# Two-layer graph attention on one core: the second scaled half of the values behind the low parts, and the mask copies ahead of the second high part

## The chip, the cores and the metric

The kernel runs on one core of a Trainium2 chip. The time is device microseconds (us) for one launch over 16 graphs, from several runs; smaller is better. TensorE multiplies matrices, VectorE (DVE in the profile), ScalarE (ACT) and GpSimd (POOL) work on tiles in SBUF, the first two also in the PSUM banks that TensorE writes, and SyncE (SP) issues the transfers.

## The reference, cut to what matters

```
h = max(layernorm(x), 0)
x = x + layer0(h, adj)            # 8 heads of 32: scores leaky_relu(a_src_i + a_dst_j + b), softmax over
                                  # the neighbours j of i, then relu(att @ (h W_proj))
h = max(layernorm(x), 0)
x = x + layer1(adj, h)            # adj or identity; 4 heads of 128, elu, then 1 head of 256
x: (16, 512, 256) float32, adj: (16, 512, 512) int32 of 0 and 1
```

## The kernel before

The 16 graphs go through a software pipeline. A **joint** is one turn of it: it works on three graphs at once, the second layer of graph `nb` ("b"; its last attention is "c"), the first layer's attention of graph `na` ("a"), and the preparation of graph `nx` (normalise, project, split its values, transpose its mask). Each engine has its own `joint` function that writes out by hand the order of that engine's instructions; an engine runs them strictly in that order, and semaphores join the engines. There are 18 joints; the first three and last three are written out, twelve run in a loop of two. `nx` and `nb` are both present in 14 of them; the first two have no `nb`, the last two no `nx`.

The end of a joint prepares the first layer's values of `nx`. The projected features lie in two PSUM banks, `a_o[0]` and `a_o[1]`, a half (two blocks of 128 nodes) in each. On VectorE `values0` multiplies a half by the gates out of PSUM into `V0` (L670), and then, both operands in SBUF, by a second gate into the other plane of `V0` (L678): the "scaled values". V0 is held as three bf16 parts in `PARTS`, so that a bf16 matmul keeps float32's digits: the high part (ScalarE, `high_parts`, L441, one instruction for each half), the rest V0 minus high (GpSimd's `rest` for half 0, L326; VectorE's `rest` for half 1, L687), the middle part (ScalarE, `middle_parts`, L446) and the low part (GpSimd's `low_part` for half 0, L331; VectorE's for half 1, L692). `rest_store` in a row is the rest, `v_store` is V0. TensorE's `all_lows` (L1036, two calls of 24 matmuls) at the start of the next joint needs both low parts.

Between these stand: `h_transposed("b")` on ScalarE (L411), the high part of the transposed features of `na` for the second layer, two halves, out of banks `b_m` and `b_g`; `h_low` on VectorE (L707), their low parts (PSUM minus the SBUF high part, into `GT_low`), which TensorE's `score_rows("b")` (L941) and `project1` (L949 to L951) need; `mask_transposed` on ScalarE (L434), which copies the transposed mask from PSUM to `MASKT` and frees the banks `a_m` and `a_g`; `final(n, (b,))` on VectorE (L750, L752, L794), the last step of the second layer for block b of graph `nb`; `bounds("b")` (L631 to L645); `no_edges` (L805, NOEDGE from MASKT) and `diagonal` (L814, L816). The next joint starts with `statistics("a")` on VectorE and, on GpSimd, `x1b` (L361), which waits for the transfer of the output of the graph before. Later `lonely` (L714) releases GpSimd's `x_and_mean` (L336).

Of the kernel before, what the change touches and what calls it, by code (L numbers as in the profile page):

```python
# [39 lines left out]
def started(n, k=0):  # L40

    return not (isinstance(n, int) and n == 0 and k == 0)


def gnn_kernel(nc, x, adj, w_proj, w_att, b_att, w1, att_src1, att_dst1, b1, w2, att_src2, att_dst2, b2, out):
# [19 lines left out]
    with ExitStack() as ctx:  # L65
# [6 lines left out]
        def bank(name, full, free):  # L72
            return Bank(ctx.enter_context(nc.psum_tensor(name, [P, 512], F32)),
                        signal(name + "_full", full), signal(name + "_free", free))
# [3 lines left out]
        a_o = [bank("a_o0", 3, 7), bank("a_o1", 3, 7)]  # L78
# [315 lines left out]
        def _(act):  # L394
# [36 lines left out]
            def mask_transposed(n):  # L431
                for half, (bk, use) in enumerate(((a_m, 5), (a_g, 1))):
                    act.wait_ge(bk.full.sem, bk.full.after(n, use))
                    act.activation(MASKT[:, 2 * half:2 * half + 2, :],  # L434
                                   bk.t[:].bitcast(BF16).rearrange("p (b i) -> p b i", b=2),
                                   ACT.Copy).then_inc(bk.free.sem, 1)

            def high_parts(n, half):
                act.wait_ge(s_u.sem, s_u.after(n, half + 1))
                b = slice(2 * half, 2 * half + 2)  # L440
                act.activation(PARTS[:, 0, b], V0[:, b], ACT.Copy).then_inc(s_hi.sem, 1)  # L441

            def middle_parts(n, half):
                act.wait_ge(s_rest[half].sem, s_rest[half].after(n, 1))
                b = slice(2 * half, 2 * half + 2)
                act.activation(PARTS[:, 1, b], REST[:, b], ACT.Copy).then_inc(s_mid.sem, 1)  # L446
# [30 lines left out]
            def mean_row(n):  # L477
                act.wait_ge(a_m.full.sem, a_m.full.after(n, 6))
                act.activation(RM[:], a_m.t[:, 0:D], ACT.Relu, scale=1.0 / N).then_inc(a_m.free.sem, 1)
# [20 lines left out]
            def joint(nb, pb, na, pa, nx, px):  # L500
                A, Bt, NX = na is not None, nb is not None, nx is not None
                if Bt:
                    if not started(nb):
                        act.wait_ge(wb_in.sem, wb_in.after(0, 16 * 8))
                        act.wait_ge(cst_b.sem, 2)
                    row_exps("b", nb, b_m, 2)
                if A:
                    mean_row(na)
                    signs(na, 0)
                    all_lows(na, (0, 1))  # L510
                    signs(na, 1)
                    all_lows(na, (2, 3))
                if A:
                    signs(na, 2)
                    head_sums(na, 0)
                for h in range(H1):
                    if NX and h == 2:
                        act.wait_ge(x_in[px].sem, x_in[px].after(nx, 16 - 8 * px))
                        normalize("a", nx, X[px], (0, 1))
                    if Bt and h >= 1:  # L520
                        elu_parts(nb, h - 1)
                    if A:
                        head_sums(na, h + 1)
                        signs(na, h + 3)
                    if NX and h == 2:
                        normalize("a", nx, X[px], (2, 3))
                if NX:
                    h_transposed("a", nx, 0, a_m, 1)
                if Bt:
                    elu_parts(nb, 3)  # L530
                if NX:
                    h_transposed("a", nx, 1, a_m, 2)
                if A:
                    head_sums(na, 5)
                    signs(na, 7)
                    head_sums(na, 6)
                if NX:
                    row_exps("a", nx, a_m, 3)
                if Bt:
                    row_exps("c", nb, b_m, 8)  # L540
                if Bt:
                    values2(nb, 0)
                if A:
                    head_sums(na, 7)
                if Bt:
                    values2(nb, 1)
                if A:
                    normalize("b", na, X1[pa], range(NB))
                if NX:
                    high_parts(nx, 0)  # L550
                if A:
                    h_transposed("b", na, 0, b_m, 1)
                    h_transposed("b", na, 1, b_g, 1)
                if NX:
                    high_parts(nx, 1)
                    mask_transposed(nx)
                    middle_parts(nx, 0)
                    middle_parts(nx, 1)

            joints(act, joint)  # L560

        @block.vector
        def _(dve):
# [99 lines left out]
            def values0(n, half):  # L663
                bk = a_o[half]
                if half == 0:
                    dve.tensor_copy(V0[:, :, :, 1, K0], SC["a"][:, :, 0:H0]).then_inc(s_den["a"].sem, 1)
                dve.wait_ge(bk.full.sem, bk.full.after(n, 1))
                for j in range(2):
                    b = 2 * half + j
                    ins = dve.tensor_tensor(V0[:, b, :, 1, 0:K0],  # L670
                                            bk.t[:, j * D:(j + 1) * D].rearrange("p (h c) -> p h c", h=H0),
                                            SC["a"][:, b, 0:H0].unsqueeze(2).to_broadcast([P, H0, K0]), ALU.mult)
                ins.then_inc(bk.free.sem, 1)
                dve.wait_ge(bk.free.sem, bk.free.after(n, 1))
                dve.wait_ge(s_den["a"].sem, s_den["a"].after(n, 1))
                for j in range(2):
                    b = 2 * half + j
                    ins = dve.tensor_tensor(V0[:, b, :, 0, :], V0[:, b, :, 1, :],  # L678
                                            SC["a"][:, b, LO:LO + H0].unsqueeze(2).to_broadcast([P, H0, C0]), ALU.mult)
                ins.then_inc(s_u.sem, 1)  # L680
# [23 lines left out]
            def h_low(n, k, bk):  # L704

                dve.wait_ge(s_hth.sem, s_hth.after(n, k + 1))
                dve.tensor_tensor(HT_b[1][:, k, :], bk.t[:], HT_b[0][:, k, :].bitcast(F32),  # L707
                                  ALU.subtract).then_inc(bk.free.sem, 1)
# [109 lines left out]
            def joint(nb, pb, na, pa, nx, px):  # L818
                A, Bt, NX = na is not None, nb is not None, nx is not None
# [65 lines left out]
                    gate_low("a", nx)  # L885
                if NX:
                    values0(nx, 0)
                if Bt:
                    final(nb, (1,))
                if NX:  # L890
                    values0(nx, 1)
                if A:
                    h_low(na, 0, b_m)
                    h_low(na, 1, b_g)
                if Bt:
                    final(nb, (2,))
                if NX:
# [303 lines left out]
```

## Time and profile before

| | |
|---|---|
| median of 3 runs | 1368.11 us (lowest 1367.99) |
| the profiled execution | 1368.26 us, of which the span from first to last instruction 1366.5 us |
| busy share | TensorE 87%, VectorE 83%, ScalarE 62%, GpSimd 43% |
| mean granted TensorE clock | 0.964 of full speed |

The one run at 2333.72 us stands alone and is left out of the comparisons. The busy shares say that no engine is full; a joint takes some 80 us, and the engines hand work to each other within it. So the question is at each place which wait ends last. A row names the line, the engine, what is written and read, and in square brackets the idle time of the engine before it with what ended that.

### The profile page before, as it was taken

What the parts mean: (1) busy time and instruction counts of PE and PEld (TensorE: products, weight loads), DVE (VectorE), ACT (ScalarE), POOL (GpSimd) and SP (SyncE); (2) the same over time, 40 slices, a digit from 0 to 9 for tenths busy, and PEclk for the clock granted to TensorE, in tenths of its full rate; (3) what the DMA queues carried; (4) which work ended last, traced back from release to release, by engine and by line L of the source; (5) the groups of instructions that cost most, each with busy time, mean ns of one, the idle gap of its engine ahead of it and who ended that gap; (6) DMA issues with size and microseconds to landing.
All of it is one profiled execution on the core that took longest, in us unless ns stands there. A gap on an engine that the chain in (4) does not pass through costs nothing.

```text
span 1366.5 us, 33040 instructions
## 1 busy us (share of the span) xinstructions
PE 1190.6 (87%) x12464; PEld 995.9 (73%) x12464; DVE 1133.8 (83%) x2379; ACT 851.4 (62%) x1506; POOL 591.4 (43%) x607
## 2 busy tenths in 40 slices
PE   4769988898989989899889989889898998899786
PEld 2548777686877768687677868767786876779664
DVE  5679797998979888897988989798888979888673
ACT  4646667575666856566676656667665776666321
POOL 2446344353634535363353536336363543635220
PEclk8769999999999999999999999999999999999898
DMA  5000100100100010000101011010101001000000
GB/s 165 17 31 18 32 26 8 47 18 32 33 30 19 17 48 18 32 32 11 39 18 47 17 33 33 1 48 17 48 18 31 33 2 47 2 17 2 1 16 16
DMA packets 27981, 38.25 MB, mean 28 GB/s; under 512 B 1457, under 2 KB 18993, under 8 KB 27825
## 3 DMA queue, kind: packets, MB, share of 16 engines
q1 hardware_dynamic: 27824, 36.05, 8.1%
q8 instruction: 113, 1.85, 0.6%
q14 instruction: 44, 0.35, 0.1%
HBM read 27.66 MB, written 8.39 MB: 26 GB/s over the span
## 4 chain that ended last, share of the span: by engine, by line
DVE 30%; issue 24%; POOL 23%; PE 16%; ACT 5%; DVEq 1%; POOLq 0%; DMA 0%; ACTq 0%
PE b_o L1065 5%; POOL LOWS L344 4%; DVE HIGH L730 4%; POOL rest_store L336 3%; POOL X L354 3%; POOL GLOWS L346 3%; ACT SIGN L465 3%; PE a_o L1036 3%; DVE weights L744 2%; POOL y_store L319 2%; POOL v_store L349 2%; DVE v_store L678 2%; DVE v_store L763 2%; PE b_m L941 2%; DVE NOEDGE L805 2%
## 5 line engine op out<-in xcount | busy, mean ns | idle before, releaser
L465 ACT ACTIVATE SIGN<-a_g,SC_a 128x512 bf16<-128x512 f32 x512 | 309.9, 693 | 32.3 <-PE a_g L1011 31.1
L1065 PEld LDWEIGHTS b_o<-V,weights 128*128 128x128 f32 x2048 | 243.6, 196 | 7.9 <-issue 6.4
L1065 PE MATMUL b_o<-V,weights 128*128 128x129 f32 x2048 | 246.4, 280 | 0.8 <-DVE V L719 0.6
L1049 PEld LDWEIGHTS a_o<-PARTS,HIGH 128*128 128x128 bf16 x6144 | 201.9, 98 | 42.5 <-issue 26.4
L1049 PE MATMUL a_o<-PARTS,HIGH 128*128 128x66 bf16 x6144 | 211.5, 195 | 24.4 <-DVE HIGH L730 24.4
L730 DVE TENSOR_TENSOR HIGH<-SIGN,NOEDGE 128x2048 bf16<-128x2048 bf16 x128 | 163.9, 1290 | 17.8 <-ACT SIGN L465 17.3
L744 DVE SCALAR_TENSOR_TENSOR weights<-b_g,SC_b,MASK 128x512 f32<-128x512 f32 x256 | 173.9, 740 | 0.0
L344 POOL TENSOR_TENSOR LOWS<-MS,SS 128x132 f32<-128x132 f32 x128 | 82.9, 647 | 203.8 <-ACT SS L474 203.8
L1081 PE MATMUL b_o<-V,weights 128*128 128x257 f32 x512 | 125.2, 393 | 11.2 <-DVE OUT L794 6.7
L949 PE MATMUL b_o<-W_high,GT_high 128*128 128x256 f32 (+1 forms) x384 | 127.5, 332 | 3.3 <-DVE V L719 3.3
L485 ACT ACTIVATE y_store<-b_m,b1c 128x512 f32<-128x512 f32 x64 | 44.3, 691 | 137.7 <-PE b_m L1090 68.4
L950 PE MATMUL b_o<-W_low,GT_high 128*128 128x256 f32 (+1 forms) x384 | 125.0, 325 | 0.0
L951 PE MATMUL b_o<-W_high,GT_low 128*128 128x256 f32 (+1 forms) x384 | 124.7, 325 | 0.1
L1081 PEld LDWEIGHTS b_o<-V,weights 128*128 128x128 f32 x512 | 95.4, 193 | 30.0 <-DVE OUT L794 12.6
L403 ACT ACTIVATE y_store<-X,shift_b,rstd_b 128x256 f32<-128x256 f32 x64 | 33.2, 590 | 127.1 <-DVE shift_b L624 127.1
L354 POOL TENSOR_TENSOR X<-v_store,rest_store 128x512 f32<-128x512 f32 x32 | 60.0, 1875 | 112.6 <-DVE v_store L763 112.6
L1036 PE MATMUL a_o<-PARTS,MASKT 128*128 128x264 bf16 x768 | 98.2, 283 | 9.2 <-DVE PARTS L692 9.2
L1036 PEld LDWEIGHTS a_o<-PARTS,MASKT 128*128 128x128 bf16 x768 | 72.1, 97 | 34.6 <-issue 11.9
L336 POOL TENSOR_TENSOR rest_store<-RM,none 128x1024 f32<-128x1024 f32 x16 | 43.9, 2743 | 115.7 <-DVE none L714 115.7
L941 PE MATMUL b_m<-GT_high,rows_w_high 128*33 128x512 f32 (+1 forms) x96 | 41.6, 433 | 54.4 <-DVE GT_low L707 35.9
L1011 PE MATMUL a_g<-GS_a,pick 128*128 128x512 f32 x128 | 62.2, 486 | 28.3 <-ACT SIGN L465 28.3
L949 PEld LDWEIGHTS b_o<-W_high,GT_high 128*128 128x128 f32 x384 | 74.3, 193 | 15.2 <-DVE V L719 6.8
(164 smaller groups left out, 2530.7 us busy)
## 6 DMA issues: line engine op xcount, KB each, us to landing
ADJ<-in_adj_dram SPq DMA_DIRECT2D x16, 1024.0 KB, 5.2
X<-in_x_dram SPq DMA_DIRECT2D x16, 512.0 KB, 3.8
out_dram<-OUT SPq DMA_DIRECT2D x16, 512.0 KB, 2.9
V<-in_L_gnn_W_dram SPq DMA_DIRECT2D x2, 512.0 KB, 8.5
WP<-in_L_gnn_W_proj_dram SPq DMA_DIRECT2D x1, 256.0 KB
weights<-in_L_gnn_W_att_dram SPq DMA_DIRECT2D x1, 256.0 KB
weights<-in_L_gnn_att_dst_dram SPq DMA_DIRECT2D x1, 256.0 KB, 8.9
weights<-in_L_gnn_att_src_dram SPq DMA_DIRECT2D x1, 256.0 KB, 8.5
```

Of the source, the lines that this page charges most:

```text
L344: pool.tensor_tensor(LOWS[:], MS[:, :, h], SS[h % 2][:, :, 1], ALU.subtract).then_inc(s_lows.sem, 1)
L354: pool.tensor_tensor(X1[p][:].rearrange("p b (h c) -> p h b c", c=K0)[:, h], T[:, h], XM.rearrange("p b (h c) -> p h b c", c=K0)[:, h], AL ...
L465: ins = act.activation(SIGN[h % 2][:, b, :], a_g.t[:], ACT.Sign, scale=-1.0, bias=SC["a"][:, b, LO + h:LO + h + 1])
L730: dve.tensor_tensor(HIGH[h % 2][:], SIGN[h % 2][:], NOEDGE[:], ALU.is_gt).then_inc(s_w["a"].sem, 1)
L744: ins = dve.scalar_tensor_tensor(W[q][:, b, :], b_g.t[:], SC[s][:, b, LO + hh:LO + hh + 1], MASK[p][:, b, :], ALU.max, ALU.mult)
L949: pe.matmul(out, hb, W_high[t][:, k, :], start=(k == 0), stop=False)
L950: pe.matmul(out, hb, W_low[t][:, k, :], start=False, stop=False)
L951: ins = pe.matmul(out, lb, W_high[t][:, k, :], start=False, stop=(k == nk - 1))
L1036: ins = pe.matmul(bk.t[:, 0:H0 * C0], MASKT[:, j, b * P:(b + 1) * P], PARTS[:, k, j, :, 1, :], start=(j == 0 and k == 0), stop=(j == NB - ...
L1049: ins = pe.matmul(bk.t[:, at:at + 2 * C0], HIGH[h % 2][:, j, b * P:(b + 1) * P], PARTS[:, k, j, h], start=(j == 0 and k == 0), stop=(j == ...
L1065: ins = pe.matmul(bk.t[:, at:at + F1 + 1], W[(p + h) % 2][:, j, b * P:(b + 1) * P], V1[:, j, h, :], start=(j == 0), stop=(j == NB - 1))
L1081: ins = pe.matmul(bk.t[:, 0:F2 + 1], W[(p + H1) % 2][:, j, b * P:(b + 1) * P], V2[:, j, :], start=(j == 0), stop=(j == NB - 1))
```

## The change

In VectorE's `values0` the scaled values become a function of their own, `scaled_values0`. For half 0 it is called in the old place. For half 1 it is called behind both `h_low` calls. In ScalarE's joint `mask_transposed` moves ahead of `high_parts(nx, 1)`. No instruction is added or dropped; lines below VectorE's `values0` move down by 3.

```diff
@@ ScalarE, joint
                 if NX:
+                    mask_transposed(nx)
                     high_parts(nx, 1)
-                    mask_transposed(nx)
                     middle_parts(nx, 0)
                     middle_parts(nx, 1)
@@ VectorE, values0
                 ins.then_inc(bk.free.sem, 1)
+
+            def scaled_values0(n, half):
+                bk = a_o[half]
                 dve.wait_ge(bk.free.sem, bk.free.after(n, 1))
                 dve.wait_ge(s_den["a"].sem, s_den["a"].after(n, 1))
                 for j in range(2):
@@ VectorE, joint
                 if NX:
                     values0(nx, 0)
+                    scaled_values0(nx, 0)
                 if Bt:
                     final(nb, (1,))
                 if NX:
                     values0(nx, 1)
                 if A:
                     h_low(na, 0, b_m)
                     h_low(na, 1, b_g)
+                if NX:
+                    scaled_values0(nx, 1)
                 if Bt:
                     final(nb, (2,))
```

VectorE in the end of a joint of the loop, from the second half of the values to the wait of `final(nb, (2,))`, before (L678 are the scaled values, L707 the low parts):

```order
L670 TENSOR_TENSOR v_store<-a_o,SC_a 128x8x32 [waits a_o1_full]
L670 TENSOR_TENSOR v_store<-a_o,SC_a 128x8x32
L678 TENSOR_TENSOR v_store<-v_store,SC_a 128x8x33 [waits den_col_a,a_o1_free]
L678 TENSOR_TENSOR v_store<-v_store,SC_a 128x8x33
L707 TENSOR_TENSOR GT_low<-b_m,GT_high 128x512 [waits ht_high_b]
L707 TENSOR_TENSOR GT_low<-b_g,GT_high 128x512 [waits ht_high_b]
```

and now, where the same instructions have the lines 681 and 710:

```order
L670 TENSOR_TENSOR v_store<-a_o,SC_a 128x8x32 [waits a_o1_full]
L670 TENSOR_TENSOR v_store<-a_o,SC_a 128x8x32
L710 TENSOR_TENSOR GT_low<-b_m,GT_high 128x512 [waits ht_high_b]
L710 TENSOR_TENSOR GT_low<-b_g,GT_high 128x512 [waits ht_high_b]
L681 TENSOR_TENSOR v_store<-v_store,SC_a 128x8x33 [waits den_col_a,a_o1_free]
L681 TENSOR_TENSOR v_store<-v_store,SC_a 128x8x33
```

The two low parts have moved ahead of the two scaled values. ScalarE in the end of the joint, as one piece of the difference (L441 is a high part, L434 a mask copy, L446 a middle part):

```order
 L411 ACTIVATE GT_high<-b_m 128x512 [waits b_m_full]
 L411 ACTIVATE GT_high<-b_g 128x512 [waits b_g_full]
-L441 ACTIVATE PARTS<-v_store 128x1056 [waits u_done]
 L434 ACTIVATE MASKT<-a_m 128x1024 [waits a_m_full]
 L434 ACTIVATE MASKT<-a_g 128x1024 [waits a_g_full]
+L441 ACTIVATE PARTS<-v_store 128x1056 [waits u_done]
 L446 ACTIVATE PARTS<-rest_store 128x1056 [waits rest_done0]
 L446 ACTIVATE PARTS<-rest_store 128x1056 [waits rest_done1]
```

The second high part, which waits for VectorE's scaled values, has moved behind the two mask copies.

## Rows read from the trace of the kernel before

**Rows 1.** Windows: two whole joints; length, busy by engine, TensorE clock, DMA.
```profile
491.43:572.95 81.52, 73.64 (x779) 62.25 (x779) 69.80 (x147) 53.04 (x96) 36.84 (x37) 0.98 0.09 28
572.95:652.66 79.71, 72.00 (x779) 60.64 (x779) 69.93 (x147) 53.03 (x96) 36.87 (x37) 1.00 0.09 28
```

**Rows 2.** The chain that ended last, 480 to 575 us: start, length, what.
```profile
496.23 1.20 DVE GT_low L707 x2
...
517.71 2.80 POOL rest_store L336
```

**Rows 3.** Timeline of one joint's end, all engines: start, length, instruction, idle before.
```profile
493.40 2.19 POOL L326 TENSOR_TENSOR rest_store<-v_store,PARTS 128x1056 f32<-128x1056 f32 x1 [3.79 <-ACT PARTS L441]
493.69 2.53 DVE L678 TENSOR_TENSOR v_store<-v_store,SC_a 128x264 f32<-128x264 f32 x2
493.71 0.59 ACT L411 ACTIVATE GT_high<-b_g 128x512 fp32r<-128x512 f32 x1
496.15 0.68 DVE L707 TENSOR_TENSOR GT_low<-b_m,GT_high 128x512 fp32r<-128x512 f32 x1
496.26 1.08 ACT L441 ACTIVATE PARTS<-v_store 128x1056 bf16<-128x1056 f32 x1 [1.96 <-DVE v_store L678]
...
497.25 1.01 ACT L434 ACTIVATE MASKT<-a_m 128x1024 bf16<-128x1024 bf16 x1
497.35 0.15 DVE L750 TENSOR_SCALAR den_b<-b_o 128x1 f32<-128x1 f32 x1
...
498.13 1.25 DVE L687 TENSOR_TENSOR rest_store<-v_store,PARTS 128x1056 f32<-128x1056 f32 x1
498.15 1.02 ACT L434 ACTIVATE MASKT<-a_g 128x1024 bf16<-128x1024 bf16 x1
...
499.06 2.06 ACT L446 ACTIVATE PARTS<-rest_store 128x1056 bf16<-128x1056 f32 x2
...
500.19 0.68 DVE L631 TENSOR_REDUCE top_b<-b_m 4x1 f32<-4x512 f32 x1
500.22 2.20 POOL L331 TENSOR_TENSOR PARTS<-rest_store,PARTS 128x1056 bf16<-128x1056 f32 x1 [4.63 <-ACT PARTS L446]
...
502.06 1.48 DVE L692 TENSOR_TENSOR PARTS<-rest_store,PARTS 128x1056 bf16<-128x1056 f32 x1
```

**Rows 4.** Timeline of the second joint's end, GpSimd and VectorE.
```profile
94.66 2.34 POOL L326 TENSOR_TENSOR rest_store<-v_store,PARTS 128x1056 f32<-128x1056 f32 x1 [3.79 <-ACT PARTS L441]
...
95.10 0.69 DVE L707 TENSOR_TENSOR GT_low<-b_m,GT_high 128x512 fp32r<-128x512 f32 x1 [0.16 <-ACT GT_high L411]
```

**Rows 5.** Timeline of the next joint's start, TensorE's waits among it.
```profile
503.36 2.39 POOL L361 TENSOR_TENSOR OUT<-X,b2r 128x1024 f32<-128x1024 f32 x1 [0.95 <-DMA out_dram<-OUT]
503.46 2.84 DVE L805 TENSOR_SCALAR NOEDGE<-MASKT 128x2048 bf16<-128x2048 bf16 x1
...
503.67 3.00 PE L1036 MATMUL a_o<-PARTS,MASKT 128*128 128x264 bf16 x24 [0.63 <-DVE PARTS L692]
...
510.92 0.50 PE L949 MATMUL b_o<-W_high,GT_high 128*128 128x512 f32 x1 [0.31 <-DVE V L719]
```

**Rows 6.** Timeline of the first joint's end: L805 alone and TensorE's first L1036.
```profile
34.50 0.68 DVE L805 TENSOR_SCALAR NOEDGE<-MASKT 128x2048 bf16<-128x2048 bf16 x1
34.63 5.11 PE L1036 MATMUL a_o<-PARTS,MASKT 128*128 128x264 bf16 x24 [2.76 <-DVE PARTS L692]
```

**Rows 7.** Windows of TensorE: length, busy, granted clock, DMA share, GB/s.
```profile
33.00:36.00 3.00, 1.37 (x7) 0.50 0.00 0
...
537.00:540.00 3.00, 2.71 (x12) 0.59 0.00 0
```

**Rows 8.** TensorE's timeline in the middle of two joints.
```profile
537.29 0.58 PE L1011 MATMUL a_g<-GS_a,pick 128*128 128x512 f32 x1 [1.81 <-ACT SIGN L465]
537.67 5.33 PE L1065 MATMUL b_o<-V,weights 128*128 128x129 f32 x32
...
619.05 3.73 PE L1065 MATMUL b_o<-V,weights 128*128 128x129 f32 x32
```

## The prediction

> **What bounds the kernel now.** I read the windows of whole joints first. They show a joint of 79.71 us in which TensorE is busy for 72.00 us and VectorE for 69.93 us [rows 1]; neither is full, so a saving counts only where the chain of waits passes. That chain comes next. In the joint that ends near 504 us it runs on VectorE without a break from the second gate of the first layer to `lonely` in the following joint, through both low parts (1.20 us for the pair), and there goes over to GpSimd's `x_and_mean`, at 517.71 us [rows 2]. So in this stretch VectorE sets the time. TensorE is close behind. It waits 0.63 us for the last low part of the values before `all_lows`, then 0.31 us before L949 [rows 5], and 1.81 us for ScalarE in the middle of the joint [rows 8]. Everything in the joint hangs on these engines and on semaphores alone; the output transfer is the only one in the stretch (it is what GpSimd's L361 waits for), and it starts from VectorE's own `final`. A shift of VectorE's work in this stretch should therefore come out as a shorter joint, so long as TensorE shifts with it.
>
> Then the timeline of the joint's end, with one thing to see. The two scaled values take 2.53 us in the second half, from 493.69 to 496.22 us, while GpSimd's `rest` runs from 493.40 to 495.59 [rows 3]. Alone the pair takes far less: each instruction reads 128x264 float32, a quarter of the 128x1056 that the rest on VectorE reads in 1.25 us [rows 3]; estimated from that row 0.3 us each and some fixed part. So VectorE stands still some 1.7 us until GpSimd lets go of what both need. The low parts behind it (L707) were ready much earlier: their second input is written by 494.30 (493.71 and 0.59) [rows 3]. And in the second joint a low part ran in 0.69 us in the midst of a GpSimd `rest` (94.66 to 97.00) [rows 4], against 0.68 without one [rows 3]. It reads PSUM and one SBUF tile, where the scaled values read two SBUF tiles. This is what the change touches.
>
> **The change part by part,** on the joint of rows 3, in absolute us of that trace.
>
> 1. VectorE, low parts first. They start when VectorE is done with the PSUM half, at 493.7, but not before ScalarE's high part of the same features; it is the instruction ahead of the L411 at 493.71, so done near 493.8. Start to start they stand 0.60 apart (1.20 for two) [rows 2, 3]: 493.84 and 494.44, the end at 495.12. They lie wholly beside the GpSimd instruction, so the price is 0.68 us each as in rows 3, or 0.69 as in rows 4, and their bounds are these two. TensorE's score rows can start 2.3 us earlier than now.
>
> 2. VectorE, scaled values. They stand at the gate from 495.04. GpSimd ends at 495.59 as before, since nothing that it waits for has moved, and so the pair ends at 496.22 as before. The second high part on ScalarE starts at 496.26 as before [rows 3]. Lower bound of the loss here: zero. Upper bound: had the low parts been held too, the pair would end 1.2 later.
>
> 3. ScalarE. The mask copies take the 1.96 us in which it now sits idle before L441 [rows 3]. They start 0.90 apart and take 1.01 and 1.02 us, so from 494.21 to 496.13. That is 0.13 us before the high part is due, a thin cover; if it is missed, each 0.1 us late costs 0.1 us in step 4. The high part ends at 497.34, and the middle part of half 0 follows at once, at 497.26, not at 499.06 (-1.8).
>
> 4. VectorE behind the pair. `final` of block 2 starts at 496.15 instead of 497.35 (-1.20) and the rest of half 1 could start 0.78 later (497.35 to 498.13), at 496.93. But it waits for the high part, to 497.38: against 498.13 that is -0.75, so 0.45 of the 1.20 goes into a new wait. Behind it stand `final` of block 3, `bounds` (500.19 becomes 499.44) and the low part of half 1 (502.06 becomes 501.31) [rows 3]. The middle part of half 1 is ready at 499.8.
>
> 5. The last low part. It now runs in 1.48 us, since GpSimd's own low part (500.22 to 502.42) is in its way for 0.36 us [rows 3]. That one now starts 1.8 us earlier, or rather when the rest of half 1 on VectorE lets it in, near 498.45, and ends at 500.65, before VectorE comes. The rest, of the same operands, takes 1.25 us [rows 3]; I take that. End: 502.56 instead of 503.54, so **-0.98 us**. Its bounds are -0.75 (1.48 stays) and -0.98. `all_lows` starts at 502.69 instead of 503.67.
>
> 6. Start of the next joint. NOEDGE (L805) takes 2.84 us because GpSimd's L361 came 0.10 us before it (503.36 against 503.46) [rows 5]; alone it takes 0.68 [rows 6]. L361 waits for the output transfer, which moves with `final` of block 3 by -0.75, to 502.61; NOEDGE would come at 502.47, now first. But `diagonal` right behind reads two SBUF tiles too and would then be the one that waits for GpSimd. In either order the two engines have 0.68 and about 2.35 us to do one after the other, from 502.5 on: `diagonal` ends at 505.6 against 506.57 now, -0.95 to -1.0. From there VectorE's statistics, gates, weights and `lonely` follow as before, and `x_and_mean` starts 0.98 us earlier.
>
> 7. The other end of the pair, TensorE. Between `project1` and `all_lows` it will sit idle about 1.7 us, where it now sits 0.63 us: its work there begins 2.3 us earlier (`project1` waits once, for `final` of block 2, some 0.3 us) and ends as much before a start that moves by only 0.98. In exchange its idle time ahead of the score rows, which ends only when both low parts are written, nearly goes. This costs nothing by itself.
>
> So a joint that has `nb` and `nx` gains 0.98 us, 14 of them 13.7 us. In the first joint, with no low parts of features, only the mask copies move: it may gain some 0.3 us. In the second the scaled values were not held up before (they began before GpSimd did) and now are, by GpSimd until 97.0 [rows 4]: some 0.3 us lost. I count the two as nothing.
>
> 8. The clock. Joints differ: 81.52 us against 79.71 [rows 1]. The long one holds a fall of TensorE's clock in its middle, after the 1.81 us of idle: 0.59 of full speed, that is, mostly at 1.2 instead of 2.4 GHz, for 3 us [rows 7], and L1065 takes 5.33 instead of 3.73 us [rows 8]. There are four such long joints, with the fall near 216, 537, 858 and 1179 us, 7.2 us in all. With other joint lengths it will be other joints, and I can't count them from rows: between none and eight or so. The shorter period may also bring fewer. I take one fewer, -1.8 us.
>
> The sum against the profiled execution: 1368.26 - 13.7 - 1.8 = **1352.8 us**. That execution is 0.15 us above the median of 1368.11, so the forecast is 1352.7, 1.1% faster. A change under 2% either way is about what a measurement of this kernel can't tell from none by that rule, and this lies inside it.
>
> **The rivals.**
>
> A, partial: the wait moves and takes more. If the mask copies are late on ScalarE, or the rest on VectorE and GpSimd's low part meet in the worse order (2.2 us of GpSimd first), the low part ends 0.3 to 0.5 us earlier, not 0.98. For it speaks the cover of 0.13 us in step 3, against it that every such row repeats within 0.02 us from joint to joint. Time: 1368.1 - 14 x 0.4 = 1362.5.
>
> B, nothing: VectorE's chain gets shorter but TensorE, with 72 of 79.7 us busy, is the true bound, and what counts is only the start of `all_lows`, which it would lose again at 510.92 or in the middle. The waits of 0.63 and 0.31 us for VectorE [rows 5] speak against it. Time 1368.
>
> C, slower: the new idle time of TensorE before `all_lows` lets its clock fall. Today it falls after 1.81 us of idle in some joints [rows 7, 8]. In the first joint `all_lows`, after 2.76 us of idle and at a clock of 0.50, took 5.11 us for its first 24 matmuls [rows 6, 7] against 3.00 [rows 5]: 2.11 us more. Of that the wait of 0.31 before L949 and as much smaller ones take about 0.6, so 1.5 us remain, 0.5 more than the joint gains. If nothing later takes it up, and it happens in all 14 joints, the time is 1368.1 + 14 x 0.5 = 1375. It decides from the point at which the fall comes in two joints of three and the lag is not made good. Against it stands the wait of 1.81 us for ScalarE in the middle, which hangs on GpSimd's chain and not on TensorE: a lag of 1.5 vanishes in it, as long as `project1` of block 3 is done when VectorE comes to it. I expect the fall in many joints, and its cost in few.
> [...]
>
> D, better: the four clock falls vanish, or NOEDGE first frees ScalarE's or VectorE's next step: 1368.1 - 13.7 - 7.2 = 1347.2.
>
> **How the numbers follow.** The forecast with its range of clock falls (1349 to 1358) 0.62, D 0.12, A 0.15, B 0.04, C 0.07. The range that holds 8 of 10 takes in D and A and leaves out B, C and the far ends: 1346 to 1363. Faster by over 2% would need 1340.7, below every case: 0.02. Slower by over 2% would need 1395.5: 0.01. Within 2%: 0.97.
>
> **What the profile after would show.** Low parts of 0.68 us beginning near 0.15 us after VectorE's PSUM half, and a scaled pair behind them that ends 2.5 us after that half as now (steps 1, 2); mask copies without idle time before the second high part, and that one right at the end of the pair (3); a wait of some 0.45 us before the rest on VectorE (4); the last low part in 1.25 us (5); NOEDGE in 0.68 us or `diagonal` held up, with their common end 0.98 us earlier (6); 1.7 us of idle before `all_lows`, and there the granted clock (7, rival C); joints of 78.7 us. The prediction is wrong if the low parts do not run beside GpSimd's `rest`, if the mask copies delay the second high part, or if a joint's time doesn't follow the end of the last low part.

## The result and the profile after

The changed kernel takes 1331.39 us (median of 4 runs, 1329.82 to 1331.93), against the 1368.11 us of the kernel before. The ratio is 0.973, with a 95% interval of 0.9717 to 0.9742: 2.7% faster, where 1.1% was forecast. The profiled execution of the changed kernel took 1331.93 us, with a span of 1330.1.

First the windows of two whole joints, each counted from one first scaled pair to the next as in [rows 1] (length, busy by engine, TensorE clock, DMA). They stand at other times, because the program is earlier by then:

```profile
481.32:559.75 78.43, 72.94 (x779) 61.92 (x779) 67.02 (x147) 53.27 (x96) 37.09 (x37) 0.98 0.09 29
559.75:637.09 77.34, 71.88 (x779) 60.59 (x779) 67.52 (x147) 53.16 (x96) 37.10 (x37) 1.00 0.09 29
```

The plain joint went from 79.71 us [rows 1] to 77.34: -2.37, where -0.98 was forecast. TensorE's busy time is what it was (71.88 against 72.00), and VectorE's fell by 2.41 us (69.93 to 67.52), with as many instructions (147). So VectorE did not do less; its instructions stood still for less time while they counted as busy. The joints with a clock fall took 81.5 us and now take 78.4. Over the 13 distances between the first scaled pairs of joints that have all parts, the first pair went from 170.65 to 171.80 us and the last from 1214.52 to 1179.73. The span's fall of 36.4 us (1366.5 to 1330.1) is then +1.15 ahead of them, -35.9 in them and -1.6 behind them. (The +1.15 holds a clock fall that is new: at 136.7 us, in the middle of the third joint, behind a wait of 1.79 us for ScalarE. L1071 takes 5.37 us there, where the same matmuls took 3.73 before the change.) Of the 35.9, 13 x 2.37 = 30.8 are the plain joint's, and some 5 the clock's.

Now the timeline of one joint's end, the place of [rows 3 and 5] (start, length, instruction, and in brackets the engine's idle time before it and what ended it):

```profile
561.72 2.20 POOL L326 TENSOR_TENSOR rest_store<-v_store,PARTS 128x1056 f32<-128x1056 f32 x1 [3.79 <-ACT PARTS L441]
...
562.16 0.69 DVE L710 TENSOR_TENSOR GT_low<-b_m,GT_high 128x512 fp32r<-128x512 f32 x1 [0.19 <-ACT GT_high L411]
562.51 1.03 ACT L434 ACTIVATE MASKT<-a_m 128x1024 bf16<-128x1024 bf16 x1
562.77 0.68 DVE L710 TENSOR_TENSOR GT_low<-b_g,GT_high 128x512 fp32r<-128x512 f32 x1
563.37 1.18 DVE L681 TENSOR_TENSOR v_store<-v_store,SC_a 128x264 f32<-128x264 f32 x2
...
564.59 1.08 ACT L441 ACTIVATE PARTS<-v_store 128x1056 bf16<-128x1056 f32 x1
...
565.58 1.07 ACT L446 ACTIVATE PARTS<-rest_store 128x1056 bf16<-128x1056 f32 x1
565.70 1.26 DVE L690 TENSOR_TENSOR rest_store<-v_store,PARTS 128x1056 f32<-128x1056 f32 x1 [0.37 <-ACT PARTS L441]
...
566.72 2.30 POOL L331 TENSOR_TENSOR PARTS<-rest_store,PARTS 128x1056 bf16<-128x1056 f32 x1 [2.80 <-ACT PARTS L446]
...
569.64 1.23 DVE L695 TENSOR_TENSOR PARTS<-rest_store,PARTS 128x1056 bf16<-128x1056 f32 x1
...
570.81 0.68 DVE L808 TENSOR_SCALAR NOEDGE<-MASKT 128x2048 bf16<-128x2048 bf16 x1
570.93 3.18 POOL L361 TENSOR_TENSOR OUT<-X,b2r 128x1024 f32<-128x1024 f32 x1 [1.90 <-DMA out_dram<-OUT]
...
571.01 3.00 PE L1042 MATMUL a_o<-PARTS,MASKT 128*128 128x264 bf16 x24 [1.46 <-DVE PARTS L695]
...
571.41 0.34 DVE L817 TENSOR_TENSOR MASK<-MASK,identb 128x384 bf16<-128x384 bf16 x1
...
571.81 1.39 DVE L605 BATCH_NORM_STATS2 stats_a<-X 128x6 f32<-128x256 f32 x4
573.23 0.90 DVE L609 TENSOR_TENSOR mv_a<-stats_a 128x4 f32<-128x4 f32 x1
```

Up to the last low part everything is as the steps had it. From the first scaled pair, the low part ended after 12.11 us before (502.06 + 1.48 - 491.43) and ends after 11.12 now. What the forecast did not have is behind it. NOEDGE took 2.84 us [rows 5] and takes 0.68, and `diagonal` (L817), which was to be held in its place, takes 0.34. GpSimd's L361 takes 3.18 us in place of 2.39: it waits 0.8 us for VectorE, not VectorE 2.2 us for it. A part comes back at once: L609, 128x4 in size and 0.17 us long in the joint before the change (its row at 508.05 us there), takes 0.90 us, until L361 is done. That is 2.16 - 0.73 = 1.43 us beyond the low part's 0.99. `none`, which `lonely` writes and for which GpSimd's `x_and_mean` waits (L714 before, 26.04 us after the first scaled pair; L717 now, 23.67), has all but 0.05 of the two together. But VectorE alone no longer sets this. The chain that ended last ran on VectorE here before the change; now it runs through ScalarE's SIGN (L465) and TensorE from the second half of `all_lows` to the matmuls that the last of VectorE's four `values1` (L722) waits for, and e4 below shows that L609's 0.73 us is covered by them. Two pieces of that chain:

```profile
572.14 2.42 ACT SIGN L465 x4
...
575.10 2.85 PE a_o L1042 x24
```

TensorE in the middle of the joint, the place of [rows 8]:

```profile
603.15 0.50 PE L1017 MATMUL a_g<-GS_a,pick 128*128 128x512 f32 x1 [0.87 <-ACT SIGN L465]
603.49 3.73 PE L1071 MATMUL b_o<-V,weights 128*128 128x129 f32 x32
```

Its wait for ScalarE was 1.81 us and is 0.87, and in the 13 joints no clock fall follows it any more. The two falls that are left in them stand elsewhere, near the score rows at the joint's end. First the windows of both, then TensorE's first score row in three joints:

```profile
489.00:492.00 3.00, 3.00 (x9) 2.36 (x9) 2.80 (x7) 2.00 (x3) 1.59 (x1) 0.56 0.50 174
...
798.00:801.00 3.00, 3.00 (x11) 2.07 (x9) 2.77 (x8) 1.84 (x2) 2.16 (x1) 0.64 0.04 8
```
```profile
487.14 0.42 PE L947 MATMUL b_m<-GT_high,rows_w_high 128*36 128x512 f32 x1 [2.19 <-issue]
...
563.51 0.42 PE L947 MATMUL b_m<-GT_high,rows_w_high 128*36 128x512 f32 x1
...
797.62 0.42 PE L947 MATMUL b_m<-GT_high,rows_w_high 128*36 128x512 f32 x1 [2.12 <-issue]
```

In the joint at 563 us TensorE goes on right behind the low parts. In the two others it stood still for over 2 us, for no semaphore, though in the first of them both low parts were done at 485.03 (484.35 and 0.68). Three more joints have such a stop, of 2.00, 1.69 and 1.88 us (at 332, 642 and 953), and no clock fall behind it; these joints are plain ones, of 77.41 to 77.43 us. The last section says what the trace has at these places.

### The profile page after: what moved, and what is told of

Same layout as the page of the kernel before. It is cut to its first block, busy times and chain, and to the rows that moved or that the text cites. A ratio compares the mean times of both kernels' runs of the same rounds, so it can differ in the third digit from the quotient of the medians.

```text
span 1330.1 us, 33040 instructions
## 1 busy us (share of the span) xinstructions
PE 1179.2 (89%) x12464; PEld 988.3 (74%) x12464; DVE 1096.9 (82%) x2379; ACT 852.9 (64%) x1506; POOL 595.9 (45%) x607
## 4 chain that ended last, share of the span: by engine, by line
issue 24%; POOL 23%; PE 22%; DVE 19%; ACT 11%; DVEq 0%; POOLq 0%; DMA 0%; ACTq 0%
PE b_o L1071 5%; ACT SIGN L465 5%; PE a_o L1042 4%; POOL GLOWS L346 4%; POOL LOWS L344 3%; POOL rest_store L336 3%; POOL X L354 3%; POOL v_store L349 2%; DVE HIGH L733 2%; PE b_o L955 2%; ACT PARTS L441 2%; DVE v_store L766 2%; PE b_m L947 2%; PE b_o L957 2%; PE a_o L1055 2%
## 5 line engine op out<-in xcount | busy, mean ns | idle before, releaser
L465 ACT ACTIVATE SIGN<-a_g,SC_a 128x512 bf16<-128x512 f32 x512 | 309.8, 693 | 26.5 <-PE a_g L1017 24.9
L1071 PEld LDWEIGHTS b_o<-V,weights 128*128 128x128 f32 x2048 | 239.8, 193 | 4.2 <-issue 1.5
L1071 PE MATMUL b_o<-V,weights 128*128 128x129 f32 x2048 | 240.8, 276 | 0.8 <-DVE V L722 0.8
L733 DVE TENSOR_TENSOR HIGH<-SIGN,NOEDGE 128x2048 bf16<-128x2048 bf16 x128 | 169.9, 1336 | 13.0 <-ACT SIGN L465 12.4
L344 POOL TENSOR_TENSOR LOWS<-MS,SS 128x132 f32<-128x132 f32 x128 | 67.1, 524 | 210.5 <-ACT SS L474 210.5
L1087 PEld LDWEIGHTS b_o<-V,weights 128*128 128x128 f32 x512 | 95.3, 193 | 30.0 <-DVE OUT L797 12.5
L957 PEld LDWEIGHTS b_o<-W_high,GT_low 128*128 128x128 f32 x384 | 73.1, 190 | 6.3
```

The lines of the kernel that those rows point to most:

```text
L344: pool.tensor_tensor(LOWS[:], MS[:, :, h], SS[h % 2][:, :, 1], ALU.subtract).then_inc(s_lows.sem, 1)
L465: ins = act.activation(SIGN[h % 2][:, b, :], a_g.t[:], ACT.Sign, scale=-1.0, bias=SC["a"][:, b, LO + h:LO + h + 1])
L733: dve.tensor_tensor(HIGH[h % 2][:], SIGN[h % 2][:], NOEDGE[:], ALU.is_gt).then_inc(s_w["a"].sem, 1)
L957: ins = pe.matmul(out, lb, W_high[t][:, k, :], start=False, stop=(k == nk - 1))
L1071: ins = pe.matmul(bk.t[:, at:at + F1 + 1], W[(p + h) % 2][:, j, b * P:(b + 1) * P], V1[:, j, h, :], start=(j == 0), stop=(j == NB - 1))
L1087: ins = pe.matmul(bk.t[:, 0:F2 + 1], W[(p + H1) % 2][:, j, b * P:(b + 1) * P], V2[:, j, :], start=(j == 0), stop=(j == NB - 1))
```

## The experiments

Ratios are to the kernel before, with their 95% interval. The question was first which half of the change brings what, and then what decides between NOEDGE and L361.

**e1, VectorE's half alone.** ScalarE's copies go back behind the high part:

```diff
                 if NX:
-                    mask_transposed(nx)
                     high_parts(nx, 1)
+                    mask_transposed(nx)
```

> Only VectorE's part of the change: the second scaled pair behind the low parts; ScalarE still makes the second high part before the mask copies. Order theory (the gain over my forecast comes from NOEDGE beginning before GpSimd's L361): the mask copies run late again, so the middle part of half 0 and GpSimd's low part stay where they are before the change, the last low part on VectorE is held by it and ends as before, L361 arrives during that low part and NOEDGE takes 2.85 us. Time 1365 to 1370. Rival (the gain comes from score rows and project1 starting 2.3 us earlier on TensorE): those are earlier here too, so most of the gain stays: 1335 to 1345.

1363.68 us, 0.9971 (0.996 to 0.9982). VectorE and GpSimd at the joint's end:

```profile
501.11 2.21 DVE L695 TENSOR_TENSOR PARTS<-rest_store,PARTS 128x1056 bf16<-128x1056 f32 x1
502.37 3.17 POOL L361 TENSOR_TENSOR OUT<-X,b2r 128x1024 f32<-128x1024 f32 x1 [0.16 <-DMA out_dram<-OUT]
503.25 2.84 DVE L808 TENSOR_SCALAR NOEDGE<-MASKT 128x2048 bf16<-128x2048 bf16 x1
```

The last low part is held by GpSimd's own low part, for 0.98 us more than its 1.23, and L361 gets in ahead of NOEDGE although it too had to wait. VectorE's half by itself is worth 0.3%.

**e2, ScalarE's half alone.** VectorE keeps its old order; ScalarE has the new one.

> Only ScalarE's part: the mask copies ahead of the second high part; VectorE in the old order. Order theory: the second high part starts at the same place as before, the middle part of half 0 is 1.8 us earlier, GpSimd's low part is out of the way, the last low part takes 1.25 instead of 1.48 us and so NOEDGE begins 0.2 us earlier, just before L361, which does not move. NOEDGE then takes 0.68 us: 0.2 + 1.4 us for a joint, 14 joints, 1340 to 1350. Rival (TensorE's earlier start is what counts): nothing on TensorE starts earlier, 1362 to 1369.

1344.86 us, 0.9832 (0.9814 to 0.9851). The same place:

```profile
494.95 1.24 DVE L692 TENSOR_TENSOR PARTS<-rest_store,PARTS 128x1056 bf16<-128x1056 f32 x1
496.02 3.41 POOL L361 TENSOR_TENSOR OUT<-X,b2r 128x1024 f32<-128x1024 f32 x1 [1.88 <-DMA out_dram<-OUT]
496.12 0.68 DVE L805 TENSOR_SCALAR NOEDGE<-MASKT 128x2048 bf16<-128x2048 bf16 x1
```

The low part isn't held, and NOEDGE isn't either, though L361 arrived 0.10 us ahead of it, as it did before the change ([rows 5]: 503.36 and 503.46, and there NOEDGE was held). So who arrives first does not decide. The two halves give 5 and 23 us alone and 37 together.

That they give 9 us more together has to do with TensorE's clock, whose mean is 0.958 in e2, under the 0.964 of the kernel before and the 0.972 of the changed one. With the old order on VectorE, TensorE still stands 2.4 to 2.5 us ahead of the score rows. In 12 of the 13 joints of e2, and in all 13 of e3 below, a clock fall follows there, and TensorE comes late to `all_lows`: in e2 it starts 12.8 us after the first scaled pair, right behind TensorE's own work, though the last low part is done at 12.0. In the changed kernel's plain joints it starts at 11.25. Those joints of e2 take 78.42 to 78.59 us, which is the length of the changed kernel's two joints with a fall at that place (78.43 and 78.35). First e3's score row in one joint and the window behind it, where the granted clock is 0.56:

```profile
491.51 0.64 PE L944 MATMUL b_m<-GT_high,rows_w_high 128*36 128x512 f32 x1 [2.51 <-DVE GT_low L710]
```
```profile
491.00:494.00 3.00, 2.49 (x6) 1.23 (x7) 2.86 (x8) 3.00 (x5) 0.00 (x0) 0.56 0.02 5
```

In the kernel before, three joints have such a fall (near 418, 739 and 1060 us) and are no longer for it (79.71 us), because VectorE sets the time there.

**e3 and e4, L361 out of the way.** In the kernel before (e3) and in the changed one (e4), GpSimd does `rstd_of` first and starts L361 only behind a later step of VectorE's:

```diff
-                    x1b(nb, pb)
                 if NX:
                     rstd_of("a", nx)
+                if Bt:
+                    if A:
+                        pool.wait_ge(s_w["a"].sem, s_w["a"].after(na, 2))
+                    x1b(nb, pb)
```

> The kernel before, with GpSimd's L361 (the residual for the output) moved behind its rstd and made to wait for the second HIGH of the joint, where VectorE works out of PSUM. Order theory: NOEDGE and the diagonal meet nobody, 2.2 us less on VectorE's chain, of which TensorE lets through 1.0 to 1.6 us, since its matmuls from all_lows on have only 0.6 us of gaps: 1346 to 1356. Rival (the place of L361 does not matter): 1366 to 1371.

> The changed kernel with L361 made to wait for the joint's second HIGH, as in the run of the kernel before with that edit (1345.2 us). Nothing of GpSimd is left near NOEDGE and the diagonal in either, so their difference is what my forecast counted for the earlier last low part: 14 times 0.98, so 1331 to 1333. If TensorE lets more through, since VectorE also loses the 0.75 us for which one small instruction of the statistics now waits for L361: down to 1325. Rival (the two gains are the same one and do not add): 1343 to 1346.

e3: 1345.18 us, 0.9831 (0.9813 to 0.9848). All 16 NOEDGE take 0.68 us. So 23 us are to be had in the kernel before from freeing NOEDGE, with no other part of the change. The 23 us are what is left after the clock falls, since each NOEDGE is 2.16 us shorter and a plain joint only 1.28 (79.71 to 78.43). e4: 1329.13 us, 0.9721 (0.9697 to 0.9745), level with the changed kernel, so L609's 0.73 us can be taken away without a clear gain. VectorE only waits for TensorE instead, ahead of its last `values1`, and `none` stands at 23.69, as it did:

```profile
579.50 0.69 DVE L725 TENSOR_TENSOR V<-b_o,SC_b 128x512 f32<-128x512 f32 x1 [0.75 <-PE b_o L960]
```

With L361 out of the way in both, the change is worth 16 us. That is near the 13.7 of steps 1 to 5, but these runs do not show it to be theirs: the 13 joints of e3 all hold a clock fall, those of e4 two, and a joint with the fall is about 1.1 us longer than one without (78.43 and 77.34 in the changed kernel, at the same end of the last low part, 11.12). The earlier low parts and the fall that they avert are not told apart.

**e5, L361 given time.** The changed kernel with a memset of 128x256 between the last low part and NOEDGE, so that L361 is there before NOEDGE:

```diff
                     low_part(nx, 1)
+                    dve.memset(pad[:], 0.0)
                     no_edges(nx)
                     diagonal(nx, px)
```

> The changed kernel with one useless VectorE instruction (a memset of 128x256 float32, some 0.2 to 0.3 us) just before NOEDGE, so that NOEDGE comes after L361 instead of 0.12 us before it. Order theory: NOEDGE takes 2.85 us again and each of 14 joints gets 1.2 to 1.7 us longer, many times the length of the instruction: 1348 to 1356. Rival (what counts is the length of VectorE's chain only): 14 times 0.25, 1333 to 1336.

1354.27 us, 0.9903 (0.9887 to 0.992). The price was right and the place wrong:

```profile
499.58 0.27 DVE L912 MEMSET pad<- 128x256 f32 x1
499.78 0.62 DVE L809 TENSOR_SCALAR NOEDGE<-MASKT 128x2048 bf16<-128x2048 bf16 x1
499.81 2.81 POOL L362 TENSOR_TENSOR OUT<-X,b2r 128x1024 f32<-128x1024 f32 x1 [2.09 <-DMA out_dram<-OUT]
500.33 2.50 DVE L818 TENSOR_TENSOR MASK<-MASK,identb 128x384 bf16<-128x384 bf16 x1
```

GpSimd gets in, but between NOEDGE and `diagonal`, which is exactly what step 6 had forecast for the changed kernel.

**e6, `diagonal` ahead of NOEDGE** in the changed kernel.

> The changed kernel with diagonal ahead of NOEDGE. L361 then arrives 0.12 us after the diagonal begins and waits. If VectorE keeps the port for as long as its next port-using instruction follows at once, NOEDGE still takes 0.68 us: 1329 to 1333. If GpSimd is let in where a tensor_tensor is followed by NOEDGE's tensor_scalar (as in the kernel before), NOEDGE takes 2.6 to 2.9 us: 1348 to 1356.

1330.67 us, 0.9736 (0.9713 to 0.9758), no change. Neither is held:

```profile
569.91 0.34 DVE L817 TENSOR_TENSOR MASK<-MASK,identb 128x384 bf16<-128x384 bf16 x1
570.04 3.18 POOL L361 TENSOR_TENSOR OUT<-X,b2r 128x1024 f32<-128x1024 f32 x1 [1.91 <-DMA out_dram<-OUT]
...
570.18 0.20 DVE L819 TENSOR_TENSOR MASK<-MASK,identb 128x128 bf16<-128x128 bf16 x1
570.32 0.67 DVE L808 TENSOR_SCALAR NOEDGE<-MASKT 128x2048 bf16<-128x2048 bf16 x1
```

L361 has waited since 570.04, and still two instructions that started later go ahead of it.

**e7, a memset of 0.07 us** (128x16) at e5's place: too short to move any arrival.

> As the run with the useless memset, but of 128x16 elements, under 0.1 us. If the order of arrival decides, NOEDGE is then about level with L361 and the outcome is open: either 1331 to 1334 or 1350 to 1355. If it is the memset between two port-using instructions that lets GpSimd in, the time is 1350 to 1355 as there.

1348.12 us, 0.9863 (0.984 to 0.9885): the loss stays.

```profile
576.16 0.07 DVE L912 MEMSET pad<- 128x16 f32 x1
576.16 0.66 DVE L809 TENSOR_SCALAR NOEDGE<-MASKT 128x2048 bf16<-128x2048 bf16 x1
...
576.44 2.60 POOL L362 TENSOR_TENSOR OUT<-X,b2r 128x1024 f32<-128x1024 f32 x1 [2.09 <-DMA out_dram<-OUT]
576.75 2.50 DVE L818 TENSOR_TENSOR MASK<-MASK,identb 128x384 bf16<-128x384 bf16 x1
```

So it is not the time that e5's memset took. (In one joint of e7, near 340 us, NOEDGE itself was held, for 2.85 us.)

**e8, e9, e10: where the small instruction stands, and what it is.** e8 has the memset ahead of the last low part, e10 has it between NOEDGE and `diagonal`. e9 has in e7's place a tensor_tensor of two SBUF tiles of 128x16.

> The changed kernel with the small memset (128x16) one place earlier, ahead of the last low part, so that the low part, NOEDGE and the diagonal still follow each other. Run theory (VectorE keeps the port over a run of instructions that each need it, and GpSimd gets in only where the run is broken or has just begun): 1330 to 1333, nothing held up. Rival (any delay of 0.1 us, or one more instruction, flips the outcome): 1346 to 1350 as with the memset behind the low part.

> The changed kernel with a small tensor_tensor of two SBUF tiles (128x16) between the last low part and NOEDGE, where the memset was. Run theory: the run is not broken, 1330 to 1333. Rival (delay or one more instruction): 1346 to 1350.

> The changed kernel with the small memset between NOEDGE and the diagonal. L361 waits there since NOEDGE began. Run theory: it gets in at the memset, the diagonal takes some 2.5 us: 1346 to 1352. Rival (once NOEDGE is first, VectorE keeps ahead): 1330 to 1333.

e8: 1346.17 us, 0.9847 (0.983 to 0.9863). e10: 1346.30 us, 0.9851 (0.9834 to 0.9867). e9: 1329.50 us, 0.972 (0.9703 to 0.9737). In e8, where my theory had the loss gone, it stayed. The plain joints of e8 and e10 take 78.53 to 78.55 us, of e7 78.57 to 78.60: with `diagonal` held as the forecast had it, the joint is close to the 78.7 us that it gave.

**e11, e12: another kind, and a memset far away.** e11 has a tensor_reduce of 128x16 in e7's place, e12 the memset behind the second scaled pair, six microseconds earlier.

> The changed kernel with a small tensor_reduce of one SBUF tile (128x16) between the last low part and NOEDGE, where the memset was. My run theory fell with the memset ahead of the low part, so two readings are left. Any instruction that does not read two SBUF tiles lets GpSimd in behind NOEDGE: 1346 to 1350, diagonal about 2.5 us. Or it is the memset itself: 1330 to 1334, diagonal 0.34 us.

> The changed kernel with the small memset (128x16) further ahead, behind the second scaled pair, some ten VectorE instructions before NOEDGE. If what a memset does to the port lasts only over the next two or three instructions: 1330 to 1334. If one more instruction in the joint (its place in the engine's queue, or the shift of the code) is what counts: 1346 to 1350.

e11: 1326.13 us, 0.9705 (0.9689 to 0.9721). e12: 1327.54 us, 0.9708 (0.9692 to 0.9725). The groups by line, which take in all 16 NOEDGE and all 16 `diagonal` of a kernel (busy, mean ns of one), first the changed kernel, then e7, e8, e9, e10, e11 and e12, each with its own fence:

```profile
L808 DVE TENSOR_SCALAR NOEDGE<-MASKT 128x2048 bf16<-128x2048 bf16 x16 | 13.0, 811 | 0.0
L817 DVE TENSOR_TENSOR MASK<-MASK,identb 128x384 bf16<-128x384 bf16 x16 | 5.4, 340 | 0.0
```
```profile
L818 DVE TENSOR_TENSOR MASK<-MASK,identb 128x384 bf16<-128x384 bf16 x16 | 33.6, 2098 | 0.0
```
```profile
L818 DVE TENSOR_TENSOR MASK<-MASK,identb 128x384 bf16<-128x384 bf16 x16 | 33.5, 2097 | 0.0
```
```profile
L818 DVE TENSOR_TENSOR MASK<-MASK,identb 128x384 bf16<-128x384 bf16 x16 | 5.4, 341 | 0.0
```
```profile
L818 DVE TENSOR_TENSOR MASK<-MASK,identb 128x384 bf16<-128x384 bf16 x16 | 35.3, 2209 | 0.0
```
```profile
L818 DVE TENSOR_TENSOR MASK<-MASK,identb 128x384 bf16<-128x384 bf16 x16 | 5.4, 340 | 0.0
```
```profile
L818 DVE TENSOR_TENSOR MASK<-MASK,identb 128x384 bf16<-128x384 bf16 x16 | 5.5, 341 | 0.0
```

The kernel's time follows this one number: with a small pad, 1346 to 1348 us where `diagonal`'s mean is 2.1 or 2.2 us, 1326 to 1331 where it is 0.34. The time of L361's arrival doesn't tell the two sorts apart: it comes up to 0.4 us after NOEDGE's start in most joints of e7 and e8, and of e9, e11 and e12 too. The two other kinds of pad are not wholly without effect: in two joints of e9 the pad itself was held (2.38 and 2.35 us), and in one of e11 NOEDGE (2.78 us). e11 and e12 stand 4 to 5 us under the changed kernel. Their plain joints are 0.2 us shorter (near 77.17, as in e9), and in place of its two long joints they have one, the one with the held NOEDGE, and none. The changed kernel was not timed beside them, and a difference this small was not followed up.

## Why the prediction was wrong

**Steps 1 to 5 held.** In us from the first scaled pair, with the forecast first (its absolute times less 491.43) and then the measurement (less 559.75): the low parts end at 3.69 and 3.70, and run in 0.69 and 0.68 us beside GpSimd's `rest`; the scaled pair ends at 4.79 and 4.80; the middle part of half 0 starts at 5.83 and 5.83; the rest of half 1 on VectorE starts at 5.95 and 5.95, behind a wait of 0.37 us (0.45 forecast); GpSimd's low part starts at 7.02 and 6.97; the last low part starts at 9.88 and 9.89 and ends at 11.13 and 11.12. The last low part's gain is 0.99 us where 0.98 was forecast. Rival A is out. So is B: the joint got shorter by all of it and more, with TensorE 93% busy. But how much of the low part's 0.99 us a joint would give alone, with NOEDGE as free in both, is not shown, as said under e4.

**Step 6 is the one that failed.** It had L361 ready at 11.18 and NOEDGE at 11.04, and both came so (11.18 and 11.06). But it went on: "In either order the two engines have 0.68 and about 2.35 us to do one after the other", and so `diagonal` would be held in NOEDGE's place. In the changed kernel GpSimd does not get in between NOEDGE and `diagonal`. It gets in behind them: L361 ends at 574.11, and less the 2.39 us that it takes unheld [rows 5] this is 571.72, where the statistics start, which read one SBUF tile. VectorE is held again only at L609. The 2.2 us of GpSimd's work that VectorE had stood still for runs beside VectorE's own, with 0.73 given back that costs nothing (e4). A plain joint gained 2.37 us and not 0.98: 1.4 us more, in 13 joints 18 of the 21 us that the forecast was short by. e5, e7, e8 and e10 put the forecast order back by a memset nearby, and lose 15 to 23 us. Rival D had named this way ("NOEDGE first frees ScalarE's or VectorE's next step"), but its sum gives it no price beside the clock's.

The step reasoned by arrival: each waits its turn, and the one that asked first is next. The Trainium skill says so too: its page "SBUF — State Buffer", section "Who interferes with whom", has VectorE and GpSimd share a pair of ports as an exclusive lock, in which the order of issue decides who is held. The rows agree on the lock and on whom it doesn't touch (the low parts from PSUM in 0.69 us beside GpSimd). They differ on the order, if an instruction asks when its row starts: L361 asked at 570.93 and was passed by `diagonal` at 571.41, in e6 by two instructions, and in e2 it had asked 0.10 us ahead of NOEDGE. By the page's rule VectorE would have lost some 2.2 us in each of these joints. The measurement decides.

**What opened it.** The part of the change that does so is ScalarE's. In e2 it alone makes the last low part free and lets NOEDGE follow it unheld, and the joint is as short (78.42 us) as when L361 is taken away altogether (e3, 78.43; TensorE's clock falls keep both there). VectorE's half alone (e1) leaves the last low part held, and NOEDGE held behind it. In each kernel here without a pad and with L361 in its place, NOEDGE in the plain joints was held where the last low part ahead of it had been held (before, e1) and only there. The place of L361 can't be the reason: it came 0.18 us before the end of the last low part in the kernel before (503.36 and 503.54) and got in, and 0.17 us before it in e2 (496.02 and 496.19) and did not. The second joint of the changed kernel shows that there is another way in:

```profile
101.26 1.28 DVE L695 TENSOR_TENSOR PARTS<-rest_store,PARTS 128x1056 bf16<-128x1056 f32 x1
101.38 3.38 POOL L361 TENSOR_TENSOR OUT<-X,b2r 128x1024 f32<-128x1024 f32 x1
102.46 2.85 DVE L808 TENSOR_SCALAR NOEDGE<-MASKT 128x2048 bf16<-128x2048 bf16 x1
```

The low part is not held, L361 waits behind it for its 1.0 us, and then NOEDGE is held after all, as order of arrival would have it. So a held low part is not needed, and that it is what gives GpSimd its turn in the plain joints is argued from these cases, not shown: no kernel held the low part by other means.

**Step 7** had 1.7 us of idle before `all_lows`; it is 1.3 to 1.5 in the joints without a stop, and nearly none in the five with one. It also had TensorE's idle time ahead of the score rows nearly gone, which holds in the joints without a stop (563.51 above) and not in the five with one. It said that the shift "costs nothing by itself" and gave it no gain. e2 and e3 show one: where the idle time stays and NOEDGE is free, the clock falls behind it in nearly every joint.

**Step 8 was mis-sized.** It took one long joint fewer out of four and 1.8 us for it. Two are left, and each costs 1.1 us (78.43 less 77.34) where it had cost 1.81 [rows 1]: 7.2 us became 2.2, a gain of 5 in the 13 joints, of which the new fall in the third joint takes 1.6 back. All four falls in the middle that step 8 counts are gone, as in rival D, for the wait there has shrunk from 1.81 to 0.87 us. The two new ones come in the joints with the two longest stops ahead of the score rows (2.19 and 2.12 us), but length does not decide: in e11 and e12 stops of 2.24 and 2.26 us have no fall behind them, and in e4 there is one behind 1.92 us. Neither do they follow the idle time before `all_lows` that rival C had in mind; behind that one, 1.3 to 1.5 us here, the clock stays full. In e1 rival C's fall does come: `all_lows` waits 2.3 to 2.4 us there in 8 of the 13 joints, a fall stands at that place in 7 of them, and these are none the longer (79.52 to 79.91 us, against 79.62 to 79.84 in the joints without any fall). The Trainium skill (page "TensorE: Matmul & The Clock Gate", section "HAM oscillation — how this bites in real kernels") describes a kernel whose bursts of matmuls are each shorter than the wait for a transfer behind them, and where the clock is low again in every round. Here the idle times are much shorter than the work between them; the clock fell behind 2 of the changed kernel's 5 stops, and in e3 behind each wait of 2.4 to 2.5 us.

## What to carry to other kernels

When two engines share something, an edit can be worth more than the time that it moves, if it changes which of them waits: read each instruction that takes several times its shortest (here NOEDGE, 2.84 against 0.68 us) and ask whether its partner's turn could fall beside work that needs no sharing. Don't cost this by order of arrival; one experiment that takes the partner away (e3) gives, ahead of any reordering, what the kernel as it is would gain. That price can be cut short by the next bound: e3 freed 2.16 us a joint and gained 1.28, because TensorE's clock then fell in each. And a joint that shrinks can take TensorE's idle times with it, and some of its clock falls (here 5 us in the 13 joints).

## What the runs showed of the hardware

A waiting GpSimd instruction does not always get its turn at the end of VectorE's current one. With low part, NOEDGE and `diagonal` back to back it waited 0.8 us in the changed kernel (3.18 less 2.39) and 1.0 in e2 (3.41). With a memset as small as 128x16 (0.07 us) ahead of the low part, behind it, or behind NOEDGE, it got in before `diagonal` in 13 or 14 of 16 joints, which then took 2.5 us: 15 to 17 us of the kernel's time. A tensor_tensor or tensor_reduce of the same size never had `diagonal` held, and neither did the memset six microseconds earlier. But in the second joint, where L361 began 0.12 us into the unheld last low part, GpSimd had its turn right behind that one in every kernel here that has ScalarE's half and L361 in its place. What a memset does that the others don't, and what decides in general, stays open; the runs show only the effect. And the wait, once it falls on VectorE, has no regard to size: L609, 128x4 elements, took 0.90 us for 0.17.

TensorE has a stop of its own. In the changed kernel, and in every experiment with VectorE's half in it (e1 and e4 to e12), its first score row comes 1.7 to 2.3 us late in five joints, always every second one, from about 330 to 980 us. The row waits for no semaphore, but the trace's other records say where it belongs. The loop over two joints has six turns, and the branches that end them on ScalarE stand at 333.9, 488.6, 644.4, 799.2, 954.9 and 1109.6 us in the changed kernel: the five stops end 1.5 to 2.0 us ahead of the first five, and the sixth, where the loop is left, has none. In each of the 55 stops of these eleven kernels, a transfer of 16 KB on the queue that loads instructions (q8) starts 2.6 to 3.1 us before the late row, takes 0.9 to 1.4 us, and ends 1.6 to 1.8 us before the row. In the changed kernel, for the row at 487.14:

```profile
q8 instruction: 1, 0.02, 3.9%
```

(window 484 to 485.5; the transfer starts at 484.53 and takes 0.93 us.) In the joint at 563 us, without a stop, there is no such transfer in the 4 us before the row. So the stop goes with the loading of instructions at the loop's return; that the loading causes it is read from this, and no kernel without the loop was run. In the kernel before, e2 and e3, where TensorE waits 2.5 us for the low parts at this place anyway, the same transfer is there, and no row shows a stop of its own. By itself the stop costs nothing that shows: 77.42 us is also the length of a joint without one.
